# The bonus diagonal of a chunked linear-attention kernel: a masked copy on VectorE in place of a product on GpSimd, with new order lists

## The chip, the cores and the metric

The kernel runs on one core of a Trainium2 chip. The metric is the device time of one execution in microseconds (us). The kernel before takes 851.38 us, the median of three runs.

## The reference, cut to what matters

Sixteen sequences of 512 tokens with 256 channels are normalised. From the normalised x comes an attention of the RWKV6 kind, and beside it a feed-forward block with binarised weights, whose result gates the attention's.

```python
mus = einsum('blnr,hnr->blnh', xp, W_x2) + x_bias        # five mixes: r, w, k, v, g
r = (x + delta * mu_r) @ W_r.T                           # w, k, v, g alike
def step(S, xs):
    kv = k_t[..., :, None] * v_t[..., None, :]
    o_t = einsum('bhk,bhkv->bhv', r_t, S + u[None, :, :, None] * kv)   # u is the bonus
    S = exp(w_t)[..., None] * S + kv
...
s = attention(xn);  g = silu(ffn(xn))
return x + s * g
```

The bonus u weighs only what a token reads of itself, so it stands on the diagonal of the attention matrix of a chunk.

## The kernel before, in words

One sequence is worked on at a time in each stage, and three sequences are in flight: A enters (layer norm, mixing, the ranks and projections), F has its attention within chunks computed, K has its output normalised, gated, projected and stored. Each engine has its own program: a prologue `first()`, a `body(A, F, K)` that a loop runs 13 times, and an epilogue `last()`. The order of the steps inside each is a list written out by hand, `do(step, row, ...)`, one list for each engine; semaphores alone tie the engines together, and an engine does nothing out of order.

The attention matrix of a sequence, transposed, is PT: 16 groups (4 chunks of 128 tokens, 4 heads) of 64 columns on 128 partitions. It is filled in this way. `bonus_in` (VectorE) forms r * u * k in zd; `diagonal` (TensorE) sums it over each head into 16 columns of back_ps; `diagonal_out` (VectorE, L1000) copies these 16 columns into p0; `diagonal_in` (GpSimd, L756) writes PT as the product of the identity ident_q and p0, both spread over 128x1024, which puts the diagonal in and zeros everywhere else. Then come six levels. Level l: `expand` (ScalarE, L447) spreads the odd blocks of r into Rx, `level` (TensorE) multiplies into back_ps, `select` (VectorE, L1015) copies the odd blocks of back_ps into PT where a mask says so, and `r_step` (VectorE, L1028) and `k_step` (GpSimd, L722) multiply the decays D into r and k. `level` 0 waits for p0 (`p0_ready`), the later ones for the select before; `select` 0 waits for `diag_done`, the later ones for the select before.

Beside it run, for A: eight pairs of `ffn1` (TensorE into hid_ps), `gelu` (ScalarE, L430, hh in f16 and hf in f32), `h_low` (GpSimd, L729, the difference of the two) and `ffn2`; `mix_rank`, the tanhs `xpw_tanhs` and `xp_tanhs`, `split_xpw` and `split_xp` on VectorE; and five mixes, each `mus` (TensorE), `mix` (VectorE, L952), `mix_sum` (GpSimd, L740) and a projection (`w_rank` and `w_proj`, `r_proj`, `k_proj`, `v_proj`, `g_proj`). `mus` 2 waits for `w_tanh` (ScalarE, L473), which needs the result of `w_rank`. `w_rank` needs the first mix sum. A `ffn1` of pair m needs the gelus up to m-2, since hid_ps has two halves. All matmuls with pairs of this kind are recorded at L1346.

In the prologue the weights are brought in by DMA and worked up: `place_ww2`, `split_wx2`, `alpha_in`, `alpha_out`, `centre_wv`, `scale_gn` and `masks_in` on VectorE (the last writes masks_s and ident_q), the signs and absolute values on ScalarE. `first_loads`, `mix_loads` (six of them) and `loads` are three groups on SyncE's queue, each with one semaphore.

## Time and profile before

| | |
|---|---|
| runs | 851.38, 852.19, 849.20 us |
| profiled execution | 850.88 us, its span 849.1 us |
| TensorE busy | 772.2 us (91%), 8608 matmuls |
| VectorE busy | 670.1 us (79%) |
| ScalarE busy | 663.4 us (78%) |
| GpSimd busy | 528.8 us (62%) |

The span runs from the first to the last instruction; about 1.8 us of the execution lie outside it. PE is TensorE, PEld its weight loads, DVE VectorE, ACT ScalarE, POOL GpSimd, SP SyncE. Busy is the union of an engine's instructions. A matmul's end is modelled, so that of two which follow each other without a gap the recorded times overlap; on the other engines too an instruction begins some 0.05 to 0.1 us before the one ahead of it is recorded as ended.

### The profile page before, as it was taken

The numbers are of one execution on the slowest core, as the hardware profiler recorded it, in microseconds if no ns is written. First come the engines' busy times: TensorE is split into PE (matmuls) and PEld (weight loads), VectorE is DVE, ScalarE is ACT, GpSimd is POOL, SyncE is SP. The second block draws the span as 40 slices with busy tenths as digits, with TensorE's granted clock in tenths as the row PEclk, the third lists the DMA queues.
The fourth block names the chain that finished last, engine by engine and source line by source line (L and its number), as shares of the span: only waits on it lengthen the run. The fifth ranks groups of instructions, "written<-read, shape, count | busy, mean of one in ns | idle before, by whom it ended". The sixth has DMA issues, their size and how long they took to land. (4 is left out here: it accounts for less than half of the span.)

```text
span 849.1 us, 23630 instructions
## 1 busy us (share of the span) xinstructions
PE 772.2 (91%) x8608; PEld 441.1 (52%) x8608; DVE 670.1 (79%) x1173; ACT 663.4 (78%) x1094; POOL 528.8 (62%) x393
## 2 busy tenths in 40 slices
PE   1879999999999999999999999999999999998755
PEld 0334645556464555656465565646455465645443
DVE  4967778878888788888888887898878888887553
ACT  5768787897978789797878879787887979786432
POOL 2657658486675848577575857756584766757321
PEclk9999999999999999999999999999999999999958
DMA  9201012030200203030020303012020302101100
GB/s 328 85 2 51 2 37 66 1 101 0 74 25 18 81 3 96 0 98 1 23 76 7 92 0 99 0 40 59 11 88 0 99 0 63 36 16 59 38 15 25
DMA packets 41115, 40.60 MB, mean 48 GB/s; under 512 B 6400, under 2 KB 39936, under 8 KB 40576
## 3 DMA queue, kind: packets, MB, share of 16 engines
q1 hardware_dynamic: 40512, 36.05, 14.1%
q10 hardware_dynamic: 576, 4.19, 1.2%
q8 instruction: 17, 0.28, 0.1%
q14 instruction: 10, 0.08, 0.0%
HBM read 23.45 MB, written 8.39 MB: 37 GB/s over the span
## 5 line engine op out<-in xcount | busy, mean ns | idle before, releaser
L729 POOL TENSOR_TENSOR hl<-hf,hh 128x512 f16<-128x512 f32 x128 | 153.8, 1206 | 93.2 <-ACT hf L430 91.7
L447 ACT ACTIVATE Rx<-RK 32x256 f32<-32x256 f32 x384 | 160.5, 418 | 14.3 <-PE back_ps L1346 4.9
L740 POOL TENSOR_TENSOR yy<-yt,xnT 128x1024 f32<-128x1024 f32 x80 | 160.4, 2006 | 2.6 <-DVE yt L952 2.5
L952 DVE SCALAR_TENSOR_TENSOR yt<-front_ps,xb_s,delta 128x512 f32<-128x512 f32 x160 | 112.8, 747 | 33.0 <-PE front_ps L1346 30.5
L430 ACT ACTIVATE hh<-hid_ps,b_s,alpha 128x512 f16<-128x512 f32 x128 | 99.3, 775 | 31.4 <-PE hid_ps L1346 24.3
L770 POOL TENSOR_TENSOR rs<-ss,minus_half 128x8 f32<-128x8 f32 x32 | 68.6, 2157 | 81.9 <-DVE ss L1059 81.9
L1015 DVE COPY_PREDICATED PT<-masks_s,back_ps 128x512 f32<-128x512 uint8 x96 | 87.2, 908 | 34.4 <-PE back_ps L1346 32.3
L1346 PE MATMUL hid_ps<-xh,sign 128*128 128x512 f16 x256 | 98.1, 383 | 12.4 <-POOL xl L763 7.8
L1346 PE MATMUL ffn_ps<-hh,sign 128*128 128x512 f16 x256 | 97.9, 382 | 1.3 <-POOL hl L729 1.3
L430 ACT ACTIVATE hf<-hid_ps,b_s,alpha 128x512 f32<-128x512 f32 x128 | 98.7, 771 | 0.0
L1346 PE MATMUL hid_ps<-xl,sign 128*128 128x512 f16 x256 | 98.0, 383 | 0.0
L1346 PE MATMUL ffn_ps<-hl,sign 128*128 128x512 f16 x256 | 97.5, 381 | 0.0
L1346 PEld LDWEIGHTS back_ps<-Rx,RK 64*64 64x64 f32 x3072 | 55.6, 137 | 58.0 <-issue 58.0
L1346 PE MATMUL back_ps<-Rx,RK 64*64 64x64 f32 x3072 | 68.3, 227 | 15.2 <-DVE PT L1015 13.3
L722 POOL TENSOR_TENSOR RK<-RK,D 128x256 f32<-128x256 f32 x80 | 53.9, 674 | 36.8 <-PE back_ps L1346 36.7
L756 POOL TENSOR_TENSOR PT<-ident_q,p 128x1024 f32<-128x1024 f32 x16 | 30.6, 1912 | 62.0 <-DVE p L1000 62.0
L1346 PE MATMUL back_ps<-og,wo_s 128*128 128x512 f32 x128 | 60.7, 619 | 3.3 <-DVE og L1073 3.3
L1028 DVE TENSOR_TENSOR RK<-RK,D 128x256 f32<-128x256 f32 x80 | 54.7, 684 | 7.7 <-ACT Rx L447 7.7
L1346 PE MATMUL front_ps<-wv_s,yy 128*128 128x256 f32 x256 | 58.0, 380 | 2.2 <-issue 1.5
L1346 PE MATMUL front_ps<-yy,wg_s 128*128 128x512 f32 x128 | 57.8, 594 | 1.4 <-ACT vf L498 1.4
L408 ACT ACTIVATE xt<-xt,offset,rstd 128x256 f32<-128x256 f32 x64 | 33.2, 590 | 27.7 <-DVE offset L902 27.7
L1346 PE MATMUL front_ps<-xps,wx_s 128*128 128x512 f16 x160 | 47.5, 378 | 7.3 <-issue 3.0
(119 smaller groups left out, 1536.0 us busy)
## 6 DMA issues: line engine op xcount, KB each, us to landing
xt<-in_x SPq DMA_DIRECT2D x16, 512.0 KB, 4.1
xres<-in_x SPq DMA_DIRECT2D x16, 512.0 KB, 3.8
out_y<-xres SPq DMA_DIRECT2D x16, 512.0 KB, 3.3
xps<-xph SPq DMA_DIRECT2D x128, 32.0 KB, 1.9
xps<-xpl SPq DMA_DIRECT2D x128, 32.0 KB, 1.9
Rx<-in_w_cols ACTq DMA_DIRECT2D x1, 1024.0 KB, 7.2
w_stage<-in_w_rows ACTq DMA_DIRECT2D x1, 1024.0 KB, 10.1
yy<-in_w_cols ACTq DMA_DIRECT2D x1, 1024.0 KB, 12.3
```

The source lines that it names most:

```text
L408: last = act.activation(xt[:, c, :], xt[:, c, :], ACT.Identity, bias=offset[:, c:c + 1], scale=rstd[:, c:c + 1])
L430: act.activation(dst[:, m % 2, :], hid_ps[:, m % 2, :], ACT.Gelu, bias=b1_s[:, m:m + 1], scale=alpha1[:, m:m + 1]).then_inc(done, 1)
L447: last = act.activation(dst, src, ACT.Copy)
L722: pool.tensor_tensor(early, early, decay_of(l, 1), ALU.mult).then_inc(k_upd, 1)
L729: pool.tensor_tensor(hl[:, m % 2, :], hf[:, m % 2, :], hh[:, m % 2, :], ALU.subtract)\
L740: pool.tensor_tensor(yy[:, o % 2, :].rearrange("p (a t) -> p a t", a=HB), yt[:, o % 2, :].rearrange("p (a t) -> p a t", a=HB), xnT[:, :, 1 ...
L756: pool.tensor_tensor(PT[:, :, :], ident_q[:, :].unsqueeze(1).to_broadcast([P, CH, Q]), p0[:, :].unsqueeze(2).to_broadcast([P, CH, Q]), ALU ...
L770: pool.tensor_tensor(rs[:, half], ss[:, half], minus_half[:, half], ALU.pow)\
L952: last = dve.scalar_tensor_tensor(yt[:, o % 2, a * T:(a + 1) * T], front_ps[:, a * T:(a + 1) * T], xb_s[:, a, k:k + 1], delta[:, a, :], AL ...
L1015: dve.copy_predicated(dst, msk, src).then_inc(sel_done, 1)
L1028: dve.tensor_tensor(late, late, decay_of(l, 0), ALU.mult).then_inc(r_upd, 1)
L1346: last = pe.matmul(dst, a, b, start=start and k == 0, stop=stop and k == len(pairs) - 1, skip_group_check=True)
```

## The change

The standing zeros of PT are written once, in the prologue on GpSimd. `diagonal_out`, p0, `p0_ready` and `diagonal_in` go. A new step on VectorE, `diagonal_put`, copies the 16 sums straight from PSUM into PT under the identity as a mask, each spread over its 64 columns; ident_q becomes uint8 for that. `level` 0 waits for `diag_done` (the put) where it waited for `p0_ready`. The lists of all engines are new: steps are moved in the prologue and in the epilogue, some in the body, and the place where the loop's body begins is another on most engines.

```diff
-        ident_q = sb("ident_q", [P, Q], F32)
+        ident_q = sb("ident_q", [P, Q], U8)
...
             pool.memset(xnT[:, :, 0:1], 0.0)
+            pool.memset(PT[:, :, :], 0.0)
             pool.memset(minus_half[:, :], -0.5).then_inc(zeros_ready, 1)
...
-            def diagonal_in(n, p, _):
-
-                once(pool, masks_ready, n)
-                pool.wait_ge(p0_ready, n)
-                wait(pool, o_psum[1], p)
-                pool.tensor_tensor(PT[:, :, :], ident_q[:, :].unsqueeze(1).to_broadcast([P, CH, Q]),
-                                   p0[:, :].unsqueeze(2).to_broadcast([P, CH, Q]), ALU.mult)\
-                    .then_inc(diag_done, 1)
...
-            def diagonal_out(n, p, _):
+            def diagonal_put(n, p, _):
+                once(dve, zeros_ready, n)
+                dve.wait_ge(masks_ready, 1)
                 dve.wait_ge(diag_psum, n)
-                wait(dve, diag_done, p)
-                dve.tensor_copy(p0[:, :].rearrange("p (b g) -> p b g", b=2),
-                                back_ps[:, :].rearrange("p (b x) -> p b x", b=2)[:, :, 0:CH // 2]).then_inc(p0_ready, 1)
+                wait(dve, o_psum[1], p)
+                dst = PT[:, :, :].rearrange("p (b g) m -> p b g m", b=2)
+                src = back_ps[:, :].rearrange("p (b x) -> p b x", b=2)[:, :, 0:CH // 2].unsqueeze(3)\
+                    .to_broadcast([P, 2, CH // 2, Q])
+                msk = ident_q[:, :].unsqueeze(1).unsqueeze(1).to_broadcast([P, 2, CH // 2, Q])
+                dve.copy_predicated(dst, msk, src).then_inc(diag_done, 1)
...
                     pe.wait_ge(rk_taken, n)
-                    pe.wait_ge(p0_ready, n)
+                    pe.wait_ge(diag_done, n)
...
             def body(A, F, K):
+                do(load_residual, K)
                 do(load_x, A)
-                do(load_residual, K)
                 do(stack, A)
                 do(store, K)
```

In the steady state, one period of each list differs as follows. TensorE: `diagonal` F stands ahead of `mus` A 0 and not behind it, `mus` A 0 behind `ffn2` A 0; `ffn2` A 1 stands behind `mus` A 1; `w_rank` stays ahead of `level` 2; `level` 3 stands ahead of `w_proj`; `ffn1` A 5 stands behind `ffn2` A 3 and `ffn1` A 6 ahead of `level` 5, each of them later or earlier by one place in the pair work; `ffn2` A 4 takes the place of `ffn1` A 6. GpSimd: `diagonal_in` goes, `k_step` F 3 and `h_low` A 3 change places. In the epilogue `ffn2` 5 and 7 of the last sequence stand right behind its `updates`.

ScalarE in the loop's body, before: from the gelu of A's pair 1 (hh, hf) over the tanhs (L453 to L463) and the tanh of the gate (L540) to the expansion of level 1 (Rx).

```order
L430 ACTIVATE hh<-hid_ps,b_s,alpha 128x512
L430 ACTIVATE hf<-hid_ps,b_s,alpha 128x512
L290 ISA
L453 ACTIVATE xps<-front_ps 128x512
L455 ACTIVATE xpt<-front_ps 128x512
L290 REGISTER_ALU
L461 ACTIVATE xph<-front_ps 128x512
L463 ACTIVATE xpt<-front_ps 128x512
L540 ACTIVATE gate<-zh 128x1024
L439 REGISTER_ALU
L447 ACTIVATE Rx<-RK 32x8x32 x4
```

The same place in the change; ahead of the first row stands the gelu of pair 0.

```order
L288 ISA
L451 ACTIVATE xps<-front_ps 128x512
L453 ACTIVATE xpt<-front_ps 128x512
L288 REGISTER_ALU
L459 ACTIVATE xph<-front_ps 128x512
L461 ACTIVATE xpt<-front_ps 128x512
L437 REGISTER_ALU
L445 ACTIVATE Rx<-RK 32x8x32 x4
L424 REGISTER_ALU
L428 ACTIVATE hh<-hid_ps,b_s,alpha 128x512
L428 ACTIVATE hf<-hid_ps,b_s,alpha 128x512
```

The gelu of pair 1 has moved from ahead of the tanhs to behind the expansion of level 1, and the gate's tanh has left this stretch for the place behind the gelu of pair 7.

VectorE in the body, before: from the low part of xp (L940) over the products of the decays (L994) and the copy into p to the first mix (yt) and the r step of level 1.

```order
L940 TENSOR_TENSOR xpl<-xpt,xph 128x512
L990 REGISTER_ALU
L994 TENSOR_TENSOR D<-D 128x32
L990 REGISTER_ALU
L994 TENSOR_TENSOR D<-D 128x16
L990 REGISTER_ALU
L994 TENSOR_TENSOR D<-D 128x8
L1000 COPY p<-back_ps 128x16
L949 ISA
L952 SCALAR_TENSOR_TENSOR yt<-front_ps,xb_s,delta 128x512 x2
L1028 TENSOR_TENSOR RK<-RK,D 128x128x2
L1015 COPY_PREDICATED PT<-masks_s,back_ps 128x512
```

The same place in the change:

```order
L926 TENSOR_TENSOR xpl<-xpt,xph 128x512
L992 COPY_PREDICATED PT<-ident_q,back_ps 128x1024
L1019 TENSOR_TENSOR RK<-RK,D 128x128x2
L935 ISA
L938 SCALAR_TENSOR_TENSOR yt<-front_ps,xb_s,delta 128x512 x2
L1006 COPY_PREDICATED PT<-masks_s,back_ps 128x512
```

The put stands where the copy into p stood, the r step of level 1 is ahead of the mix, and the three products of the decays have moved ahead of the r step of level 0.

VectorE at the start of the prologue, in the change: the first sequence's statistics, the parts of wx0, and then the placing of ww2 (L1111) ahead of the shift (L895).

```order
L873 BN_STATS stats<-xt 128x6 x4
L878 BN_AGGR meanvar<-stats 128x2 x4
L882 TENSOR_SCALAR var_eps<-meanvar 128x4
L888 SCALAR_TENSOR_TENSOR offset<-meanvar,rstd 128x4
L1093 CAST wx_h<-wx_f 128x512
L1095 TENSOR_TENSOR wx_l<-wx_f,wx_h 128x512
L1111 COPY ww_z<-ww_f 64x128 x2
L895 TENSOR_TENSOR delta<-xnT 128x1024
```

Before, ww2 was placed between the first and the second mix of this sequence, and `masks_in` between its third mix and the second sequence's statistics; now `masks_in` stands behind `first_mix` of the second sequence, and the statistics ahead of the first sequence's third mix.

## Rows read from the trace of the kernel before

**Rows 1.** The page: busy time, share of the span and instructions of each engine.

```profile
PE 772.2 (91%) x8608; PEld 441.1 (52%) x8608; DVE 670.1 (79%) x1173; ACT 663.4 (78%) x1094; POOL 528.8 (62%) x393
```

**Rows 2.** The windows: stretch, length, busy us per engine, clock, DMA.

```profile
400.00:448.90 48.90, 47.29 (x539) 27.19 (x538) 40.76 (x72) 40.78 (x69) 33.04 (x25) 1.00 0.14 43
...
20.00:57.80 37.80, 30.41 (x115) 13.77 (x116) 29.37 (x43) 26.06 (x38) 22.29 (x15) 0.95 0.20 61
...
47.58:50.99 3.41, 3.23 (x4) 1.33 (x5) 1.04 (x2) 0.00 (x0) 2.98 (x2) 0.50 0.00 0
```

**Rows 3.** The waits of TensorE: waiting tile and releaser, us, count, longest.

```profile
PE back_ps L1346 <- DVE PT L1015: 13.3, 20, 1.6
```

**Rows 4.** The timeline of TensorE in one period: start, length, operation, wait.

```profile
416.76 0.69 PE L1346 MATMUL back_ps<-Rx,RK 64*64 64x64 f32 x32
...
422.86 0.69 PE L1346 MATMUL back_ps<-Rx,RK 64*64 64x64 f32 x32 [0.55 <-DVE PT L1015]
423.73 0.59 PE L1346 MATMUL front_ps<-xps,wx_s 128*128 128x512 f16 x2 [0.18 <-issue]
...
427.51 1.98 PE L1346 MATMUL front_ps<-yy,wr_s 128*128 128x512 f32 x4
```

**Rows 5.** The timeline of VectorE, same stretch.

```profile
414.87 0.69 DVE L940 TENSOR_TENSOR xpl<-xpt,xph 128x512 f16<-128x512 f32 x1 [0.30 <-ACT xpt L463]
415.48 0.59 DVE L994 TENSOR_TENSOR D<-D 128x32 f32<-128x32 f32 x3
...
417.49 0.93 DVE L1028 TENSOR_TENSOR RK<-RK,D 128x256 f32<-128x256 f32 x1
...
421.08 0.42 DVE L1028 TENSOR_TENSOR RK<-RK,D 128x256 f32<-128x256 f32 x1
421.42 1.29 DVE L1015 COPY_PREDICATED PT<-masks_s,back_ps 128x512 f32<-128x512 uint8 x1
```

**Rows 6.** The timeline of ScalarE, same stretch.

```profile
414.43 1.06 ACT L540 ACTIVATE gate<-zh 128x1024 f32<-128x1024 f32 x1
415.38 1.76 ACT L447 ACTIVATE Rx<-RK 32x256 f32<-32x256 f32 x4
417.17 0.78 ACT L430 ACTIVATE hh<-hid_ps,b_s,alpha 128x512 f16<-128x512 f32 x1
...
418.51 1.67 ACT L447 ACTIVATE Rx<-RK 32x256 f32<-32x256 f32 x4
...
423.25 0.38 ACT L473 ACTIVATE wt<-front_ps 128x256 f32<-128x256 f32 x1
```

**Rows 7.** The timeline of GpSimd, same stretch.

```profile
416.24 1.90 POOL L756 TENSOR_TENSOR PT<-ident_q,p 128x1024 f32<-128x1024 f32 x1 [3.59 <-DVE p L1000]
418.10 1.03 POOL L722 TENSOR_TENSOR RK<-RK,dF 128x256 f32<-128x256 f32 x1
419.09 1.99 POOL L740 TENSOR_TENSOR yy<-yt,xnT 128x1024 f32<-128x1024 f32 x1
...
422.06 1.15 POOL L729 TENSOR_TENSOR hl<-hf,hh 128x512 f16<-128x512 f32 x1
```

**Rows 8.** Groups by form, and the masked copies of PT: count, shortest/median/longest ns.

```profile
L961 DVE SCALAR_TENSOR_TENSOR sg<-tg,front_ps 128x1024 f32<-128x1024 f32 x16 | 19.4, 1214 | 0.0
...
L1015 DVE COPY_PREDICATED PT<-masks_s,back_ps x96: 693/720/1332, 73.6 to 816.0; 128x512 f32<-128x512 uint8 x96
```

**Rows 9.** The head: the DMA of b_s, and SyncE's, VectorE's and TensorE's timelines.

```profile
b_s<-in_b SPq DMA_DIRECT2D x1, 4.0 KB, 11.1
...
5.11 0.52 SPq L366 DMA_DIRECT2D b_s<-in_b  x1
...
14.45 1.23 DVE L909 TENSOR_TENSOR delta<-xnT 128x1024 f32<-128x1024 f32 x1 [5.61 <-ACT xnT L415]
...
43.96 1.41 DVE L887 BATCH_NORM_STATS2 stats<-xt 128x6 f32<-128x256 f32 x4
...
47.76 3.57 PE L1346 MATMUL front_ps<-yy,wk_s 128*128 128x512 f32 x4 [3.12 <-DVE yt L952]
```

More of the change, by code:

```diff
@@ L875, in last @@
                 do(k_step, ROWZ, 5)
+                do(h_low, ROWZ, 6)
                 do(h_low, ROWZ, 7)
@@ L1267, in body @@
                 do(y0_low, A)
+                do(decays, F, range(4, 7))
                 do(r_step, F, 0)
@@ L1295, in last @@
                 do(spread, ROWY)
-                do(z_silu, ROWY)
+                do(decays, ROWZ, range(1, 4))
                 do(bonus_in, ROWZ)
@@ L1639, in first @@
                 do(ffn2, ROW1, 4)
+                do(ffn1, ROW1, 7)
                 do(ffn2, ROW1, 5)
@@ L1654, in first @@
                 do(o_proj, ROW0, 0)
+                do(s_transpose, ROW0, 1)
                 do(mix_rank, ROW2)
-                do(s_transpose, ROW0, 1)
                 do(s_transpose, ROW0, 0)
-                do(ffn2, ROW2, 0)
                 do(ffn1, ROW2, 2)
                 do(diagonal, ROW1)
-                do(level, ROW1, 0)
-                do(mus, ROW2, 0)
-                do(ffn1, ROW2, 3)
-                do(ffn2, ROW2, 1)
-                do(ffn1, ROW2, 4)
-                do(mus, ROW2, 1)
-                do(level, ROW1, 1)
-                do(w_rank, ROW2)
-                do(level, ROW1, 2)
-                do(mus, ROW2, 2)
-                do(ffn2, ROW2, 2)
-                do(ffn1, ROW2, 5)
-                do(w_proj, ROW2)
-                do(level, ROW1, 3)
-                do(r_proj, ROW2)
-                do(level, ROW1, 4)
-            def body(A, F, K):
+            def body(A, F, K):
+                do(ffn2, F, 0)
+                do(mus, F, 0)
+                do(level, K, 0)
+                do(ffn1, F, 3)
+                do(mus, F, 1)
+                do(ffn2, F, 1)
+                do(level, K, 1)
+                do(ffn1, F, 4)
+                do(w_rank, F)
+                do(level, K, 2)
+                do(mus, F, 2)
+                do(ffn2, F, 2)
+                do(level, K, 3)
+                do(w_proj, F)
+                do(r_proj, F)
+                do(level, K, 4)
                 do(ffn2, F, 3)
+                do(ffn1, F, 5)
                 do(mus, F, 3)
-                do(ffn2, F, 4)
+                do(ffn1, F, 6)
                 do(level, K, 5)
@@ L1684, in body @@
                 do(k_transpose, K)
-                do(ffn1, F, 6)
+                do(ffn2, F, 4)
                 do(mus, F, 4)
@@ L1707, in body @@
                 do(ffn1, A, 2)
-                do(mus, A, 0)
                 do(diagonal, F)
-                do(ffn2, A, 0)
-                do(level, F, 0)
-                do(ffn2, A, 1)
-                do(ffn1, A, 3)
-                do(mus, A, 1)
-                do(ffn1, A, 4)
-                do(level, F, 1)
-                do(w_rank, A)
-                do(level, F, 2)
-                do(mus, A, 2)
-                do(ffn2, A, 2)
-                do(ffn1, A, 5)
-                do(w_proj, A)
-                do(level, F, 3)
-                do(r_proj, A)
-                do(level, F, 4)
-            def last():
+            def last():
+                do(ffn2, ROWZ, 0)
+                do(mus, ROWZ, 0)
+                do(level, ROWY, 0)
+                do(ffn1, ROWZ, 3)
+                do(mus, ROWZ, 1)
+                do(ffn2, ROWZ, 1)
+                do(level, ROWY, 1)
+                do(ffn1, ROWZ, 4)
+                do(w_rank, ROWZ)
+                do(level, ROWY, 2)
+                do(mus, ROWZ, 2)
+                do(ffn2, ROWZ, 2)
+                do(level, ROWY, 3)
+                do(w_proj, ROWZ)
+                do(ffn1, ROWZ, 5)
+                do(r_proj, ROWZ)
+                do(level, ROWY, 4)
                 do(mus, ROWZ, 3)
@@ L1739, in last @@
                 do(attend, ROWY, 1)
+                do(ffn1, ROWZ, 7)
                 do(g_proj, ROWZ)
@@ L1749, in last @@
                 do(level, ROWZ, 0)
-                do(ffn1, ROWZ, 7)
-                do(ffn2, ROWZ, 5)
                 do(level, ROWZ, 1)
@@ L1758, in last @@
                 do(updates, ROWZ)
+                do(ffn2, ROWZ, 5)
                 do(ffn2, ROWZ, 6)
+                do(ffn2, ROWZ, 7)
                 do(attend_states, ROWZ)
```

290 lines of the change are left out of this document (140 added, 150 removed).

## The prediction, on record before the changed kernel ran

> **What bounds the kernel now.** I read the busy shares first: TensorE is busy for 91% of the span, no other engine for more than 79% [rows 1]. The windows say where the rest lies: over one period of the loop, 48.90 us, TensorE works 47.29 us at the full clock, while the first sequence, from 20 to 57.8, holds only 30.41 us of work in 37.8 [rows 2]. So the loop is a chain of dense TensorE work with small holes, and a change gains or loses there only what it does to the holes. The list of TensorE's waits names the largest: 13.3 us in 20 waits for the masked copies into PT [rows 3]. The timelines of the four engines over the middle of one period show how tight it is: level 2 waits for the second masked copy (421.42 + 1.29 = 422.71, level 2 at 422.86), and the next mixing matmul starts 0.10 us after ScalarE's wt (423.25 + 0.38; 423.73) [rows 4 to 6]. Two chains thus end together: VectorE's from 415.5, and ScalarE's from 414.43, which has no pause up to wt. I write A for the sequence that enters, F for the one whose attention runs, and walk the new order through this period with the durations and offsets of these rows.
>
> **The put itself.** It replaces a copy of 16 elements and GpSimd's product (1.90 us [rows 7]) by one VectorE copy of 1024 elements per partition under a mask, source in PSUM. A VectorE operation of that length with a PSUM source takes 1.21 us [rows 8]; that is the lower bound. A masked copy of half the length takes 1.29 us at level 1, where it writes in runs of two elements [rows 5], but 0.72 in the middle of all 96 [rows 8]; so 2.6 is the upper bound. The put writes runs of 64, nearest to the fast ones, and I take 1.24 (1.15 to the next start). It starts when the low split at 414.87 is through, 415.5, and ends at 416.75. Level 0 now waits for it and not for the small copy: 416.9 against 416.76. That is cheap, because one mixing matmul pair was moved in front of it. On VectorE the three small decay products and the copy go (0.7 from 415.48), and the r step of level 1, 0.85 with the product beside it, takes 0.34; so the first select starts at 418.3, where it does now. Nothing is won or lost up to here.
>
> **The lock.** The r steps read two SBUF tensors. One of 256 elements takes 0.42 us at 421.08, but 0.93 at 417.49, where it runs over GpSimd's product (416.24 + 1.90 = 418.14) and ends 0.28 after it [rows 5, 7]. So an r step that comes while GpSimd works stands until GpSimd's instruction is done, and then needs 0.28. The Trainium skill has this rule (SBUF — State Buffer, the section "SBUF: two separate sides"): whichever of a two-input VectorE operation and a GpSimd operation starts first holds the pair for its whole length. The trace agrees, with 0.28 us behind the release; with the full 0.42 there the sum would be 13 x 0.14 = 1.8 us higher. It speaks for the put, which frees the r step of level 1, and against the new order, as follows.
>
> **ScalarE's order.** Before the first expansion of F it drops the gate's tanh (0.95, 414.43 to 415.38) and takes in the second gelu pair of A (1.34, by 417.17 to 418.51) [rows 6]. Its pause before 412 is no place for that pair any more. So the chain to wt is 0.39 longer: wt would start at 423.64. The pair's second half ends at 417.6, and GpSimd's h_low of it (1.15) stands ahead of the k step of level 0 (0.99 to the next start) and the first mix sum: 417.7 + 1.15 + 0.99 = 419.8, and the sum (1.99) ends at 421.8, against 419.09 + 1.99 = 421.08 now [rows 7]. Removing the 1.90 us product has gained GpSimd nothing here. Who waits: w_rank, which would start at 421.9, behind the sum; and by the lock the r step of level 2, which still comes at 421.04, stands until 421.8 and ends at 422.1. The second select then ends at 423.3, level 2 starts at 423.45 (422.86 now), the third expansion starts at 422.2 and takes 1.70, wt (0.38) ends at 424.3, and the mixing matmul starts at 424.4 against 423.73: 0.65 late. Behind it level 3 and w_proj run ahead of the sixth ffn1, and w_proj waits 0.1 for its yt; r_proj starts at 427.5, as now [rows 4], but with a ffn1 (0.86) still to do. At k_proj the work done is equal again and the lag is about 0.7 us. Nothing later in the period has slack: TensorE is dense, and VectorE's states come behind the same matmuls. Thirteen periods stand in the loop: 13 x 0.73 = **+9.5 us**.
>
> **The head.** VectorE now places ww2 before it shifts the first sequence, and that needs the six mixing loads, the last of which lands at 5.11 + 11.1 = 16.2 us; the shift, now at 14.45, starts at 16.7: everything is 2.3 later [rows 9]. Against that, the copies of the masks no longer stand ahead of the second sequence's statistics, to which VectorE comes at 43.96 and behind which k_proj waits 3.12 us; that wait also gave the half clock, 1.2 GHz, from 47.58 to 50.99 [rows 2, 9], so k_proj took 3.57 us in place of 1.8. It would start at 47.45 and end at 49.25: 2 us ahead. Of the second sequence I find slightly less, as the masks' copies and the put now stand before its ranks: **-1.5 us**, between -4 and +2. The new zero of PT is written while the first x is on its way, and costs nothing. The order of the DMAs puts the load of x behind that of the residual; it would land about 1 us before its statistics: free, cost up to 1 us a period if the two transfers crowd each other.
>
> **The tail.** The last sequence has the put on its path in place of a product: about -0.3; two ffn2 blocks moved behind its updates give +0.3 at the half clock that already stands there. Zero, up to 2 either way by where the clock rises.
>
> **The sum.** 9.5 - 1.5 + 0 = +8. The profiled execution took 850.88 us, 0.5 under the median of the runs, 851.38; against its own time that is 858.9, and I say **858.5 us**.
>
> **The rivals.**
> (1) The lock does not decide the r step of level 2, because the mix sum starts a little earlier or gives way. For it: at 421.08 an r step starts just as a mix sum ends, so 0.7 us decide. Then only ScalarE's 0.39 stands: 13 x 0.42 = 5.5, with the head +4: about 855.
> (2) The put runs at the slow rate, 2.4. Then VectorE's chain, 1.15 longer, passes the lock and level 2 starts near 424.0, 0.5 later than above: 13 x 1.2 = 15.6, less 1.5: 865. Against it: its runs are long. The Trainium skill says on its page SBUF — State Buffer (section "Door 1: The DMA port swizzle") that SBUF has lines of 16 bytes, four fp32 elements, and that leaving a line early costs; the trace agrees, 1.29 for runs of two [rows 5] and 0.72 for the median, whose runs are of four and more [rows 8], and by it the put takes the fast rate.
> (3) Faster. The wait for the masked copies (0.55 us a period before level 2, part of the 13.3) goes, since VectorE loses the r step's stall and w_rank fills the gap, and ScalarE's longer chain is covered by the same gap. Condition: wt ends by 423.2, for which the expansions or gelus would have to start 0.4 earlier than I find. Then 13 x -0.5 = -6.5, with the head -8: 843; with half of it and no head, 848. From the trace: the r step's 0.5 is truly gained; against it, ScalarE has no pause in the whole chain.
> (4) All of it cancels: period unchanged, head -1.5: 849.5.
> That the change does not do what it says is not seen: each sequence rewrites every masked place, and the diagonal by the put.
>
> **How the numbers follow.** This case with its own spread (0.5 to 1.0 a period, head and tail) 0.40; (1) 0.18; (2) 0.07; (3) 0.20; (4) 0.15. A measurement of this kernel tells 0.3%, 2.6 us. Faster by more: 0.22 ((3) and the low edge of (4)). Within: 0.16. Slower: 0.62. My own case alone spans 854 to 864; the range reaches to (2) and through (4) to the weak form of (3): 847 to 865.5.
>
> **What would show it.** In the new trace: the put at about 1.24 us, and TensorE's level 0 waiting some 0.3 us for it; the r step of level 1 at 0.42 and the one of level 2 near 1.0 with a mix sum of GpSimd beside it; the gelu pair between the first expansion and the next pair; the mixing matmul behind level 2 waiting 0.3 us for wt; a period near 49.6 us; k_proj of the first sequence starting near 47.5 without half clock. A period of 48.9 or less would prove the walk through ScalarE wrong, a put of 2 us or more the first term, a shift of the first sequence before 16 us the head.

## The result, and the profile after

The changed kernel takes 858.33 us (median of 6 runs, 857.95 to 859.07), the kernel before 850.96 (6 runs): a ratio of 1.009, 95% interval 1.0077 to 1.0103. The forecast was 858.5. The total came out as forecast, but its three terms did not. Both profiled executions can be cut at the start of the transposes of a sequence's x on TensorE (the first row of hid_ps<-ident_s of each sequence); the forecast's terms are these stretches, and the spans differ by 7.4 us:

| stretch | before | after | difference | forecast |
|---|---|---|---|---|
| start to the third sequence's x transpose | 103.28 | 104.13 | +0.85 | -1.5 |
| from there to the last sequence's (13 periods) | 636.41 | 641.93 | +5.52 | +9.5 |
| from there to the end | 109.4 | 110.4 | +1.0 | 0 |

The first line of the page and one period of the loop in the windows of the changed kernel answer to [rows 1, 2]. The period is 49.38 us where it was 48.90, with 47.48 us of TensorE in it where there were 47.29; GpSimd has lost its product. From the fourth sequence on all periods are 0.34 to 0.51 longer; the first of the thirteen is 0.14 shorter (49.37 for 49.51), so that the sum is 5.5 and not 13 x 0.48.

```profile
PE 774.5 (90%) x8608; PEld 441.7 (52%) x8608; DVE 670.7 (78%) x1173; ACT 663.5 (77%) x1094; POOL 496.6 (58%) x378
```

```profile
400.40:449.78 49.38, 47.48 (x542) 27.29 (x539) 40.78 (x73) 40.84 (x68) 30.90 (x23) 1.00 0.14 42
```

In TensorE's list of waits, the wait for the masked copies (now line 1006) went from 13.3 us [rows 3] to 12.4, and the put (line 992) has a wait of its own, all of it in the head and the tail and none in the loop's steady periods (it begins at 69.61, 124.13, 765.81 and 810.41):

```profile
PE back_ps L1337 <- DVE PT L1006: 12.4, 19, 1.6
...
PE back_ps L1337 <- DVE PT L992: 3.5, 4, 1.6
```

The timelines of TensorE, VectorE, ScalarE and GpSimd in the same part of a period as [rows 4 to 7]. This period begins at 400.40, that of the rows before at 397.38, so 3.02 must be taken off a time here to compare it.

```profile
417.94 0.64 PE L1337 MATMUL back_ps<-ones_s,zd 64*64 64x2 f32 x32 [0.31 <-DVE xres L1077]
...
420.15 0.69 PE L1337 MATMUL back_ps<-Rx,RK 64*64 64x64 f32 x32
...
424.91 1.08 PE L1337 MATMUL front_ps<-yy,ww_s 128*64 128x256 f32 x8 [0.16 <-POOL yy L739]
426.41 0.69 PE L1337 MATMUL back_ps<-Rx,RK 64*64 64x64 f32 x32 [0.42 <-DVE PT L1006]
427.28 0.59 PE L1337 MATMUL front_ps<-xps,wx_s 128*128 128x512 f16 x2 [0.17 <-issue]
```

```profile
418.70 1.31 DVE L992 COPY_PREDICATED PT<-ident_q,back_ps 128x1024 f32<-128x1024 uint8 x1
419.90 0.42 DVE L1019 TENSOR_TENSOR RK<-RK,D 128x256 f32<-128x256 f32 x1
...
421.54 1.33 DVE L1006 COPY_PREDICATED PT<-masks_s,back_ps 128x512 f32<-128x512 uint8 x1
...
423.96 1.09 DVE L1019 TENSOR_TENSOR RK<-RK,D 128x256 f32<-128x256 f32 x1
424.97 1.30 DVE L1006 COPY_PREDICATED PT<-masks_s,back_ps 128x512 f32<-128x512 uint8 x1
```

```profile
417.56 1.74 ACT L445 ACTIVATE Rx<-RK 32x256 f32<-32x256 f32 x4
...
420.66 0.78 ACT L428 ACTIVATE hh<-hid_ps,b_s,alpha 128x512 f16<-128x512 f32 x1
...
424.37 0.77 ACT L428 ACTIVATE hf<-hid_ps,b_s,alpha 128x512 f32<-128x512 f32 x1
425.08 1.70 ACT L445 ACTIVATE Rx<-RK 32x256 f32<-32x256 f32 x4
426.80 0.38 ACT L471 ACTIVATE wt<-front_ps 128x256 f32<-128x256 f32 x1
```

```profile
420.85 1.16 POOL L728 TENSOR_TENSOR hl<-hf,hh 128x512 f16<-128x512 f32 x1 [5.46 <-ACT hf L428]
421.96 0.85 POOL L721 TENSOR_TENSOR RK<-RK,dF 128x256 f32<-128x256 f32 x1
422.77 2.00 POOL L739 TENSOR_TENSOR yy<-yt,xnT 128x1024 f32<-128x1024 f32 x1
```

The reader should see: the put takes 1.31 (1.20 to the next start); level 0 starts 0.14 behind its recorded end. The r step of level 1 (419.90) is at its free 0.42, that of level 2 (423.96) takes 1.09, over GpSimd's mix sum (422.77 + 2.00 = 424.77), and ends 0.28 behind it. The low split of A's second gelu pair stands ahead of the k step, as forecast, and w_rank waits for the sum (424.91). Level 2 starts at 426.41, less 3.02: 423.39 (forecast 423.45). The mixing matmul starts at 424.26 (forecast 424.4, before 423.73): 0.53 late. By the end of the period 0.48 of it is left. But look at ScalarE: its third expansion starts at 425.08, and the last gelu ahead of it starts at 424.37, and a gelu here takes 0.67 to the next start: it is through at 425.04. Whether the standing r step matters at all is not to be seen from this; an experiment decides it below.

The head, after, to be held against [rows 9]: TensorE's k_proj of the first sequence; VectorE placing ww2 and shifting; and in the second sequence VectorE and GpSimd.

```profile
47.06 1.98 PE L1337 MATMUL front_ps<-yy,wk_s 128*128 128x512 f32 x4 [0.64 <-DVE yt L938]
```

```profile
15.44 0.46 DVE L1111 COPY ww_z<-ww_f 64x128 f32<-64x128 f32 x2 [6.61 <-DMA b_s<-in_b]
15.92 1.23 DVE L895 TENSOR_TENSOR delta<-xnT 128x1024 f32<-128x1024 f32 x1
...
60.62 2.04 DVE L1087 CAST masks_s<-sgt 64x192 uint8<-64x192 f32 x1
...
79.68 2.28 DVE L1019 TENSOR_TENSOR RK<-RK,D 128x256 f32<-128x256 f32 x1 [0.88 <-ACT Rx L445]
...
83.72 2.10 DVE L1019 TENSOR_TENSOR RK<-RK,D 128x256 f32<-128x256 f32 x1 [0.44 <-ACT Rx L445]
```

```profile
79.68 2.00 POOL L739 TENSOR_TENSOR yy<-yt,xnT 128x1024 f32<-128x1024 f32 x1
...
83.55 1.99 POOL L739 TENSOR_TENSOR yy<-yt,xnT 128x1024 f32<-128x1024 f32 x1
```

k_proj starts at 47.06 and takes 1.98 in place of 3.57: the first sequence wins its 2.1 us (45.47 from x transpose to x transpose, 47.55 before). The second gives 3.1 back (48.64 for 45.50). The masks' cast stands 2.04 us in front of its ranks, and two r steps stand 2.28 and 2.10 us, each for a mix sum of GpSimd that starts in the same instant as they do or just before.

How the head divides differs from one execution to the next, since the shift waits for the DMA of b_s to land. e2, e3, e4, e6 and e7 below have the same steps up to there (e2 with the product): their shift starts between 16.34 and 18.63, their first sequence takes 45.5 to 47.9 us and their second 46.8 to 48.7, and in four of the five no r step takes more than 1.39 us. The sum is steadier: the third sequence's x transpose starts at 103.5 to 105.1 in these six executions, and at 102.4 to 103.3 in the four of the kernels with the old prologue (before, e1, e5, e9). So the new prologue is the dearer one, by 1.4 us in the mean.

### The profile page after: what moved, and what is told of

Same layout as the page of the kernel before. It is cut to its first block, busy times and chain, and to the rows that moved or that the text cites. A ratio compares the mean times of both kernels' runs of the same rounds, so it can differ in the third digit from the quotient of the medians.

```text
span 856.5 us, 23626 instructions
## 1 busy us (share of the span) xinstructions
PE 774.5 (90%) x8608; PEld 441.7 (52%) x8608; DVE 670.7 (78%) x1173; ACT 663.5 (77%) x1094; POOL 496.6 (58%) x378
## 4 chain that ended last, share of the span: by engine, by line
PE 67%; DVE 15%; issue 9%; ACT 6%; DMA 2%; SPq 1%; DVEq 0%; POOL 0%; POOLq 0%; ACTq 0%
PE front_ps L1337 26%; PE back_ps L1337 19%; PE ffn_ps L1337 9%; PE hid_ps L1337 8%; DVE PT L1006 4%; DVE yt L938 3%; DVE RK L1019 3%; PE hid_ps L1347 2%; PE back_ps L1551 2%; DVE xres L1077 1%; DMA b_s<-in_b 1%; DVE xpl L926 1%; ACT xps L451 1%; ACT Rx L445 1%; ACT xpt L453 1%
## 5 line engine op out<-in xcount | busy, mean ns | idle before, releaser
L728 POOL TENSOR_TENSOR hl<-hf,hh 128x512 f16<-128x512 f32 x128 | 150.5, 1180 | 177.6 <-ACT hf L428 177.6
L760 POOL TENSOR_TENSOR rs<-ss,minus_half 128x8 f32<-128x8 f32 x32 | 70.5, 2217 | 78.7 <-DVE ss L1050 78.7
L1337 PE MATMUL back_ps<-Rx,RK 64*64 64x64 f32 x3072 | 69.3, 230 | 16.8 <-DVE PT L1006 12.4
L721 POOL TENSOR_TENSOR RK<-RK,D 128x256 f32<-128x256 f32 x80 | 56.1, 701 | 40.0 <-PE back_ps L1337 38.6
L1019 DVE TENSOR_TENSOR RK<-RK,D 128x256 f32<-128x256 f32 x80 | 48.6, 608 | 10.0 <-ACT Rx L445 10.0
L1337 PEld LDWEIGHTS front_ps<-wv_s,yy 128*128 128x128 f32 x256 | 48.5, 190 | 9.8 <-issue 1.1
L1337 PEld LDWEIGHTS hid_ps<-xh,sign 128*128 128x128 f16 x256 | 24.9, 97 | 47.3 <-ACT sign L542 11.5
```

The source lines that it names most:

```text
L721: pool.tensor_tensor(early, early, decay_of(l, 1), ALU.mult).then_inc(k_upd, 1)
L728: pool.tensor_tensor(hl[:, m % 2, :], hf[:, m % 2, :], hh[:, m % 2, :], ALU.subtract)\
L760: pool.tensor_tensor(rs[:, half], ss[:, half], minus_half[:, half], ALU.pow)\
L1019: dve.tensor_tensor(late, late, decay_of(l, 0), ALU.mult).then_inc(r_upd, 1)
L1337: last = pe.matmul(dst, a, b, start=start and k == 0, stop=stop and k == len(pairs) - 1, skip_group_check=True)
```

## The experiments

Times into the period are counted from the sequence's x transpose, so that kernels can be compared; in the kernel before, the first select starts at 20.96, the second expansion of ScalarE at 21.13, the third at 24.17, level 2 at 25.48, the mixing matmul behind it at 26.35. In the table, the first column is what the first two sequences take together, the second the steady period (mean from the fifth to the last sequence), the third from the last x transpose to the end, all from the profiled execution; the median is of all runs.

| kernel | first two | period | last | median us | ratio, 95% |
|---|---|---|---|---|---|
| before | 93.05 | 48.90 | 109.4 | | |
| the change | 94.11 | 49.38 | 110.4 | 858.3 | 1.0077 to 1.0103 |
| e1 put only | 93.26 | 49.84 | 108.4 | 866.0 | 1.0169 to 1.0203 |
| e2 order only | 94.14 | 51.44 | 110.1 | 883.3 | 1.0363 to 1.0398 |
| e3 two moves of ScalarE undone | 93.51 | 49.38 | 111.2 | 859.2 | 1.0075 to 1.0118 |
| e4 r step, one SBUF source | 93.89 | 49.32 | 111.1 | 858.6 | 1.0070 to 1.0104 |
| e5 put, three moves | 92.31 | 50.39 | 112.7 | 874.3 | 1.0264 to 1.0323 |
| e6 r step, PSUM source | 94.78 | 49.58 | 109.0 | 858.4 | 1.0072 to 1.0130 |
| e7 tail undone | 94.02 | 49.38 | 111.0 | 857.9 | 1.0062 to 1.0122 |
| e8 e5 and masks_in moved | 89.22 | 50.39 | 111.4 | 869.6 | 1.0215 to 1.0273 |
| e9 put, two moves | 92.46 | 49.07 | 107.6 | 854.7 | 1.0040 to 1.0087 |
| e10 early decays, masks_in moved | 89.46 | 49.58 | 108.1 | 858.3 | 1.0078 to 1.0113 |
| e11 before, masks_in moved | 88.09 | 48.90 | 109.2 | 845.9 | 0.9930 to 0.9961 |
| e12 e10, diagonal first | 89.53 | 49.17 | 111.3 | 853.1 | 1.0024 to 1.0049 |

One number ties the loops of this table together. In every steady period the next x transpose starts 22.96 to 23.07 us after ScalarE starts wt; the only exceptions are those periods of e6 that take 49.65, and two of e2. wt follows the third expansion without a pause, 1.70 to 1.72 after that one's start. Into the period, wt starts at 25.86 in the kernel before, 26.41 in the change, 26.03 in e9, 26.14 in e12, 26.29 in most periods of e3, 26.54 in e10, 26.79 in e1, 27.37 in e5 and 28.24 in e2. So a change costs the loop what it costs the start of the third expansion, and the question of each run is what holds that back.

**e1, the put alone.** The kernel before with the put in the place of the copy into p, GpSimd's product gone, all lists as they were.

```diff
-                do(diagonal_out, F)
+                do(diagonal_put, F)
                 do(mix, A, 0)
                 do(r_step, F, 1)
-                do(diagonal_in, F)
-                    pe.wait_ge(p0_ready, n)
+                    pe.wait_ge(diag_done, n)
```

> The kernel before with the put alone: every list as before, the copy into p replaced by the put at its place, GpSimd's product gone, level 0 waiting for the put. VectorE wins the stall of the r step (0.5) and the copy (0.17) and pays 1.2, so its chain to level 2 is 0.5 longer and ScalarE's is unchanged. If the longer of the two chains sets the period: +0.25 to +0.5 us a period (49.15 to 49.4) and 854 to 858 us, tail +1. If the put as such costs nothing and only the new order does: period 48.9, 851 to 852 us.

Measured: period 49.84, 0.94 more, twice what was expected at most. VectorE's timeline shows put, mix and r step of level 1, ScalarE's what came of it (this period begins at 403.21):

```profile
421.84 1.30 DVE L994 COPY_PREDICATED PT<-ident_q,back_ps 128x1024 f32<-128x1024 uint8 x1
423.03 1.40 DVE L940 SCALAR_TENSOR_TENSOR yt<-front_ps,xb_s,delta 128x512 f32<-128x512 f32 x2
424.34 0.86 DVE L1021 TENSOR_TENSOR RK<-RK,D 128x256 f32<-128x256 f32 x1
```

```profile
425.24 1.69 ACT L447 ACTIVATE Rx<-RK 32x256 f32<-32x256 f32 x4 [0.81 <-DVE RK L1021]
```

The second expansion waits 0.81 us for the r step, which the put and the mix hold back, and which still stands for GpSimd, now for its k step of level 0 (0.86; it had 0.93 beside the product), so that the 0.5 that the expectation counted as won did not come. The expansion starts at 22.03 into the period, 0.90 late, and wt with it. I had followed the put to the select and forgotten this reader of the r step. The median lies 3.7 us above the profiled execution (862.3, the fastest of five); that part no profile here explains.

**e2, the order alone.** The changed kernel with the product and the small copy.

```diff
                 do(h_low, F, 1)
+                do(diagonal_in, K)
                 do(k_step, K, 0)
-                do(diagonal_put, F)
+                do(diagonal_out, F)
```

> The changed kernel's order with GpSimd's product as before (put in at the head of its k steps) and the small copy into p. If ScalarE's longer chain sets the period, it stays at 49.4 or rises by up to 0.4, since the r step of level 1, now ahead of the mix, stands for the product until 20.8 into the period; head as in the changed kernel: 857 to 863 us. If the put is what costs, the period is 48.9 and the time 852 us.

Measured: period 51.44 (51.22, but for two longer ones). On GpSimd the second low split stands ahead of the product, as in the kernel before; but its gelu pair now comes late, it waits 5.38 us for it, the product stands behind it, and the first select waits for the product (period from 410.03; GpSimd, then VectorE):

```profile
430.47 1.16 POOL L729 TENSOR_TENSOR hl<-hf,hh 128x512 f16<-128x512 f32 x1 [5.38 <-ACT hf L430]
431.58 1.90 POOL L756 TENSOR_TENSOR PT<-ident_q,p 128x1024 f32<-128x1024 f32 x1
```

```profile
433.57 1.32 DVE L1015 COPY_PREDICATED PT<-masks_s,back_ps 128x512 f32<-128x512 uint8 x1 [2.41 <-issue]
```

So 1.9 us of product do hang on the path here: the expectation had kept in mind what stood behind the product on GpSimd, and not the select. The put in the old order costs 0.94 a period, the new order with the product at this place 2.5, both together 0.48. The 2.5 is not the price of the new order as such: p is copied at 428.28 to 428.45, and in the idle time of GpSimd ahead of the split (until 430.47) the product's 1.90 would have fitted. An order with the product there was not run, so what the new order is worth without the put stays open. The first sequences agree with the changed kernel's (94.1): what the head lost is the order's doing, not the put's (93.26 in e1).

**e3, ScalarE's two moves undone.** In the loop of the changed kernel:

```diff
                 do(gelu, A, 0)
+                do(gelu, A, 1)
                 do(xpw_tanhs, A)
                 do(xp_tanhs, A)
+                do(z_tanh, F)
                 do(expand, F, 1)
-                do(gelu, A, 1)
```

> The changed kernel with two moves of ScalarE undone in the loop: the gate's tanh back ahead of the expansion of level 1, the second gelu pair back behind the first. If the period is longer by ScalarE's work between the last split tanh and wt (1.34 in, 0.95 out): wt 0.4 earlier, period 48.9 to 49.0, 851.5 to 853 us. If VectorE's put or TensorE's order is the cause: period 49.4 as before, 858 us.

Measured: 49.38 again in the mean, but it is a mean of two: eight of the eleven periods take 49.27, three 49.65. In the eight, two other waits have taken the place of most of the 0.4 (period from 400.14; VectorE, then ScalarE):

```profile
418.76 1.30 DVE L992 COPY_PREDICATED PT<-ident_q,back_ps 128x1024 f32<-128x1024 uint8 x1 [0.34 <-PE back_ps L1337]
```

```profile
423.38 0.78 ACT L428 ACTIVATE hh<-hid_ps,b_s,alpha 128x512 f16<-128x512 f32 x1 [0.35 <-issue]
```

The gelu pair at its old place makes the tanhs and, behind them, the last residual 0.33 later; the diagonal needs that residual, and the put waits 0.34 for the diagonal. And the fourth gelu pair waits 0.35, in the new TensorE order until the second ffn2 has freed its buffer (that one's last matmul ends at 423.29). wt gains 0.12 of the 0.42. In the three, the third expansion waits for the r step of level 2 besides (period from 547.93; VectorE, GpSimd, ScalarE):

```profile
571.90 0.98 DVE L1019 TENSOR_TENSOR RK<-RK,D 128x256 f32<-128x256 f32 x1
```

```profile
571.86 0.74 POOL L721 TENSOR_TENSOR RK<-RK,D 128x256 f32<-128x256 f32 x1 [0.19 <-PE back_ps L1337]
```

```profile
572.91 1.69 ACT L445 ACTIVATE Rx<-RK 32x256 f32<-32x256 f32 x4 [0.25 <-DVE RK L1019]
```

r step and k step start within 0.05 us of each other, and either one stands for the other: here the r step takes 0.98 and the k step 0.74, in the eight periods 0.42 and 1.06. With ScalarE's moves undone the lock does reach wt, then, by 0.38 us in these three. Neither of the two expectations holds: ScalarE's two moves cost 0.11, and behind them other waits of the new order stand close.

**e4 and e6, the lock at level 2.** Two ways to free the r step of level 2 in the loop. e4 multiplies by 1.0 with one SBUF source; e6 copies 256 elements of PSUM. Both leave that level's decay out.

```diff
+                if l == 2 and not isinstance(n, int):
+                    dve.tensor_scalar(late, late, 1.0, None, ALU.mult).then_inc(r_upd, 1)
+                    return
                 dve.tensor_tensor(late, late, decay_of(l, 0), ALU.mult).then_inc(r_upd, 1)
```

> The changed kernel whose r step of level 2 reads one SBUF tensor in place of two in the loop (the product with that level's decays is left out), so that it need not wait for GpSimd's mix sum beside it. If the stall of this r step (1.09 in place of 0.42) makes the mixing matmul late, as the prediction says: it shortens the period by 0.2 to 0.3, to 49.1 to 49.2, 854 to 856 us. If ScalarE's chain alone decides, the stall lies beside it: period 49.35 to 49.4, 857.5 to 858.5 us, though level 2 itself starts 0.5 us earlier.

Measured: period 49.32, but the r step still stood for 0.95 of its time. The edit had not taken the wait away, so this run told little. e6 did:

```diff
+                    dve.wait_ge(lev_psum, held(dve, L * p + l))
...
+                    dve.tensor_copy(part, src).then_inc(r_upd, 1)
```

> The changed kernel whose r step of level 2 is, in the loop, a copy of 256 elements out of PSUM (the decay product is left out), since the operation with one SBUF tensor still stood for 0.95 beside GpSimd. If an operation with a PSUM source is free of GpSimd: it takes 0.4, and level 2 starts some 0.5 us earlier. The prediction's step says that the mixing matmul and the period then gain 0.2 to 0.3 (49.1 to 49.2, 855 us). The rival, ScalarE's chain alone: the third expansion starts behind its gelu pair at 24.64 into the period in any case, mixing matmul at 26.84, period 49.33 to 49.38, 857.5 to 858.5 us.

VectorE, ScalarE and TensorE of e6 (period from 401.92):

```profile
425.46 0.42 DVE L1024 COPY RK<-back_ps 128x256 f32<-128x256 f32 x1
...
428.25 0.94 DVE L1026 TENSOR_TENSOR RK<-RK,D 128x256 f32<-128x256 f32 x1 [1.14 <-ACT Rx L445]
```

```profile
426.54 1.68 ACT L445 ACTIVATE Rx<-RK 32x256 f32<-32x256 f32 x4
```

```profile
427.43 0.69 PE L1344 MATMUL back_ps<-Rx,RK 64*64 64x64 f32 x32
428.72 0.59 PE L1344 MATMUL front_ps<-xps,wx_s 128*128 128x512 f16 x2 [0.59 <-issue]
```

The r step takes 0.42, level 2 starts 0.50 earlier (25.51 for 26.01), and the third expansion starts at 24.62, for 24.68. wt starts at 26.32, for 26.40, and the mixing matmul at 26.80, for 26.88. So freeing this r step is worth 0.08 us, not the 0.26 of the prediction: ScalarE's gelu pair holds the expansion until then in any case. The r step of level 3 (428.25), which had been free, now stands 0.94 beside GpSimd in most periods, behind wt, which makes them 49.65 where the others take 49.31. A lock that is taken away at one place turns up at another.

**e5 and e8, mending the put.** The put in the old order with three moves in the loop; e8 also moves masks_in in the head.

```diff
+                do(decays, F, range(4, 7))
                 do(r_step, F, 0)
...
-                do(decays, F, range(4, 7))
                 do(diagonal_put, F)
-                do(mix, A, 0)
                 do(r_step, F, 1)
+                do(mix, A, 0)
...
-                do(z_tanh, F)
                 do(expand, F, 1)
+                do(z_tanh, F)
```

> The put with the order of the kernel before and three moves in the loop: the last three decays ahead of the first r step, the r step of level 1 ahead of the mix (as in the changed kernel), and ScalarE's expansion for level 1 ahead of the gate's tanh, so that this r step finds it ready. Theory, from the run with the put alone: what the put costs is the r step of level 1 behind put and mix, for which ScalarE's second expansion waits (22.03 in place of 21.13). Then the put ends at 19.3 into the period, level 0 starts at 19.4 as before, the r step ends at 19.7, the first select starts at 20.96 as before, and the period is 48.9 to 49.0: 850 to 853 us. Rival: 1.2 us more on VectorE has no room in any order: period 49.3 or more, 857 us or more.

Measured: period 50.39, worse than the put alone. VectorE and GpSimd (period from 405.40):

```profile
418.27 2.45 DVE L982 TENSOR_TENSOR D<-D 128x32 f32<-128x32 f32 x3
...
421.70 0.68 DVE L1079 TENSOR_TENSOR xres<-back_ps,xres 128x512 f32<-128x512 f32 x1
```

```profile
417.90 2.57 POOL L730 TENSOR_TENSOR hl<-hf,hh 128x512 f16<-128x512 f32 x2 [5.12 <-ACT hf L430]
```

In the old order GpSimd makes two low splits in a row here (2.57 us). Three small products that take 0.6 us together need 2.45 beside them, so the first residual starts at 16.30 (14.77 before), and diagonal and put are 0.8 late. In the changed kernel the same decays take 0.59: its first gelu pair stands behind the activation that writes zh and comes at 12.3 into the period (10.99 before), so the first low split starts at 13.84 (12.50 before), when the decays are done. The moved second pair is not what buys this, for e3, which moves it back, has the same 0.59.

**e7, the tail.** The changed kernel with the last ffn blocks back among the levels.

```diff
                 do(level, ROWZ, 0)
+                do(ffn1, ROWZ, 7)
+                do(ffn2, ROWZ, 5)
...
                 do(attend, ROWZ, 1)
+                do(ffn2, ROWZ, 7)
```

> The changed kernel with the last ffn blocks of the last sequence back among the levels (the eighth ffn1 and the sixth ffn2 behind level 0, the eighth ffn2 behind the attention). If their move behind the updates is what costs the tail its 1.0 us, by work on the path and an earlier fall of the clock: from the last x transpose to the end 109.3 to 109.7 us in place of 110.4, the half clock begins later, 857 to 857.5 us. If the put behind the diagonal is what costs it: 110.4 and 858.3 us as before.

Measured: 111.0 from the last x transpose to the end, 857.9 us: no gain. And the tail is no fixed number: with the same epilogue the changed kernel has 110.4, e4 111.1, e6 109.0, and the six kernels with the put in the old epilogue (e1, e5, e8, e9, e10, e12) 107.6 to 112.7. The 1.0 us between before and after is smaller than that. The tails differ with TensorE's granted clock: its mean over this stretch is 0.90 in the three shortest (e1, e9, e10: 107.6 to 108.4), 0.88 in the kernel before (109.4), 0.86 in the changed one (110.4), and 0.84 to 0.86 in e3, e4, e7 and e12 (111.0 to 111.3). e5, the longest, has 0.85; e8 (111.4 at 0.88) and e11 (109.2 at 0.86) fit less well. What sets how long the half clock stands there, no run separates.

**e9, the put with two moves.** e1 with the r step ahead of the mix and one TensorE block ahead of level 0:

```diff
                 do(diagonal_put, F)
-                do(mix, A, 0)
                 do(r_step, F, 1)
+                do(mix, A, 0)
...
                 do(ffn2, A, 0)
-                do(level, F, 0)
                 do(ffn2, A, 1)
+                do(level, F, 0)
```

> The put in the order of the kernel before, with two moves alone in the loop: the r step of level 1 ahead of the mix on VectorE, the second ffn2 ahead of level 0 on TensorE. GpSimd's low splits stay where they are, so nothing stands at 12.9 into the period as it did with the decays moved there. Theory: the put costs only what waits behind it. Put 18.6 to 19.8, r step ready at 20.15, level 0 at 20.25 without a wait, first select at 21.5, r step of level 2 at 23.9 to 24.25, third expansion at 24.3 (24.17 before): period 48.9 to 49.05, 850 to 854 us. Rival: 1.2 us on VectorE passes into the period somewhere else: 49.3 or more, 857 us or more.

VectorE and ScalarE (period from 400.29):

```profile
418.93 1.31 DVE L994 COPY_PREDICATED PT<-ident_q,back_ps 128x1024 f32<-128x1024 uint8 x1
420.12 0.42 DVE L1021 TENSOR_TENSOR RK<-RK,D 128x256 f32<-128x256 f32 x1
...
421.76 1.31 DVE L1008 COPY_PREDICATED PT<-masks_s,back_ps 128x512 f32<-128x512 uint8 x1
```

```profile
424.62 1.69 ACT L447 ACTIVATE Rx<-RK 32x256 f32<-32x256 f32 x4
```

Measured: period 49.07, 854.7 us. The second expansion no longer waits for the r step; the first select starts at 21.47, the third expansion at 24.33, 0.16 late, and the period is 0.17 longer. Two moved lines take 0.77 of the put's 0.94 away. The first of them, the r step ahead of the mix, is in the changed kernel too, the second is not; the changed kernel's period is 0.31 longer than this one.

**e10 and e12, the rest of it.** e10 adds the early decays and the expansion ahead of the tanh to the put; e12 has TensorE make the diagonal ahead of the first mixing matmul as well.

```diff
-                do(decays, F, range(1, 4))
                 do(bonus_in, F)
+                do(decays, F, range(1, 7))
...
+                do(diagonal, F)
                 do(mus, A, 0)
-                do(diagonal, F)
```

> The put in the order of the kernel before; in the loop the last three decays follow the first three, early in the period where GpSimd is idle, the r step of level 1 stands ahead of the mix, and the expansion for level 1 ahead of the gate's tanh; in the head masks_in behind the offset of the second norm. Theory: the put starts at 18.1 and level 0 at 19.4 as before, first select at 20.96, period 48.9; with 4 us from the head 846 to 849 us. If the decays make o_gate or the first mix late: period 49.2 or more, 851 us or more.

> The version with the early decays, with one more move in the loop: TensorE makes the diagonal ahead of the first mixing matmul, since the put stood for it until 18.6 into the period (0.42 of wait). Theory: diagonal 17.3 to 17.9, put 18.1 to 19.3, r step of level 1 at 19.65, first select at 21.0, third expansion at 24.2, period 48.9 to 48.95, and with the moved masks_in 843 to 847 us: the put as cheap as the product it replaces, and not cheaper. Rival: the wait only moves (the residual that the diagonal needs, or the first mix of VectorE): period 49.2 or more, 849 us or more.

Measured: e10 49.58, e12 49.17; the theories of both, about 48.9, missed, and their rivals' numbers came. In e10 the put finds VectorE free at 18.1 but waits until 18.60 for the diagonal's PSUM; in e12 it starts at 18.20, the first select at 21.04 (20.96 before), and the third expansion still waits 0.18 for the r step of level 2, which comes behind a mix that waited for TensorE. Level 2 starts at 25.74 (25.48 before), and the period is 0.27 longer. No order tried here brought the put down to the product's 48.90.

**e8 and e11, the head.** masks_in behind the offset of the second norm, in VectorE's idle time; e11 does only this, to the kernel before.

```diff
                 do(mix, ROW0, 2)
-                do(masks_in, ROW0)
                 do(ln_stats_step, ROW1)
                 do(mix, ROW0, 3)
                 do(ln_offset, ROW1)
+                do(masks_in, ROW0)
```

> The version of the first run of this call, with masks_in, in the head, behind the offset of the second sequence's norm, in VectorE's idle time ahead of the last mix. If what delays k_proj in the head is masks_in (5.4 us, most of it standing for GpSimd) ahead of the statistics: k_proj starts 2 to 5 us earlier, without the half clock, and the second sequence takes what it took before (45.6), not the 48.6 of the changed kernel: 847 to 850 us. If the second sequence gives it back, as in the changed kernel: 850 to 853 us.

> The kernel before with masks_in moved in the head behind the offset of the second norm, nothing else. From the run with this move in another version (fourth sequence's x transpose 3 to 4 us earlier, no half clock behind k_proj): period 48.9 unchanged, 846.5 to 848 us, ratio 0.995 to 0.997. If the second sequence gives it back: 851 us.

Measured: e8's first two sequences take 89.2 us where e5's take 92.3; its 869.6 us, where 847 to 850 were expected, are the loop's 50.39. And e11 is at 845.9 us, ratio 0.9946 (0.9930 to 0.9961), faster than both kernels. TensorE and VectorE of e11:

```profile
44.70 1.98 PE L1346 MATMUL front_ps<-yy,wk_s 128*128 128x512 f32 x4 [0.64 <-DVE yt L952]
```

```profile
37.97 1.39 DVE L887 BATCH_NORM_STATS2 stats<-xt 128x6 f32<-128x256 f32 x4
...
44.63 0.24 DVE L1096 CAST masks_s<-sgt 64x192 uint8<-64x192 f32 x1
...
44.99 0.26 DVE L1096 CAST masks_s<-sgt 64x192 uint8<-64x192 f32 x1
```

k_proj starts at 44.70 with a wait of 0.64 where there was one of 3.12 [rows 9], at full clock (1.98 for 3.57), and the two casts take 0.24 and 0.26, since GpSimd idles from 44.20 to 45.58. The second sequence does not give it back (44.98, for 45.50).

## Why the prediction came out, step by step

The total was right to 0.2 us, and that is partly luck: the loop was forecast 4.0 too dear, head and tail together 3.4 too cheap.

- **The put itself**: right. 1.31 for the forecast 1.24 (1.20 to the next start for 1.15), level 0 at 420.15 - 3.02 = 417.13 on the clock of the rows before (forecast 416.9), the r step of level 1 at its free 0.42, the first select at 418.52 (forecast 418.3). These 0.2 us late were not in the sum. The 0.3 us that level 0 was to wait for the put is not there: it starts 0.14 behind the put's end and has no wait in the list.
- **The lock**: the r step of level 2 stood 1.09 us and ended 0.28 behind the mix sum, as forecast. That this makes the third expansion and wt late was wrong. The step that failed is "the third expansion starts at 422.2": the walk put it behind the r step (422.1) and so gave wt 0.26 of lateness beyond ScalarE's own. It started at 422.06 on that clock, right behind the gelu pair, and e6, with the r step out of the way, has wt only 0.08 earlier. ScalarE's pair was through at 425.04 and the r step at 425.05, so the standing cost almost nothing more.
- **ScalarE's order**: the chain to wt is 0.42 longer (9.24 for 8.82; forecast 0.39) and starts 0.11 later, which was not forecast. That gives the 0.53 at the mixing matmul, all of it. "At k_proj the lag is about 0.7" was too much: it is 0.44 there and 0.48 at the end of the period. Thirteen periods gave 5.5 us, the number of rival (1), whose reason (the mix sum comes early or gives way) is not what happened, though its consequence, that ScalarE's part alone stands, is.
- **What this step is a cause of**: that the lateness comes over ScalarE's queue is shown by the walk, by e6 and by the 23.0 us from wt to the end of the period. But the chain's extra length is not a price by itself: e3 takes it away and wins 0.11 in most periods, since the gelu pair then waits for TensorE's new order. Against the old order with the put (e1, +0.94) the new order wins 0.46; against the best order tried (e9, +0.17) it loses 0.31. The prediction called the put free. In the new order it holds nothing back on the way to wt that the trace shows; in the old one it costs 0.94.
- **The head**: the first sequence won 2.1 us, as forecast ("2 us ahead"), and k_proj ran at full clock, as forecast (47.06, for 47.45); in part by luck. The shift started at 15.92, 1.5 later than before and not 2.3, and the prediction had named a shift before 16 us as the sign that its head was wrong; in the other executions with this prologue it came at 16.3 to 18.6, and their first sequences took 45.5 to 47.9 us. "Of the second sequence I find slightly less" was wrong: 3.1 us went there, with r steps of 2.28 and 2.10 and a cast of 2.04 beside GpSimd, and in the other executions 1.3 to 3.2. I had applied the lock to the loop, where I had a timeline to walk along, and not to the second sequence, whose order is its own.
- **The tail**: +1.0 for a forecast of 0, within its range of 2, and within the scatter of tails of the same code (109.0 to 111.1 with this epilogue). It goes with a lower mean clock, 0.86 for 0.88; beyond that its cause stays open.
- **The rivals**: the put at 2.4 us (2) is refuted by its row, the faster loop (3) and the cancelling one (4) by the period.

Open: the profiled executions of e1 and e10 (862.3 and 855.0 us), which the periods explain, are the fastest of their kernels, and the other runs lie 2 to 5 us above them. These had a lower mean granted clock: e1 0.986 in the profiled execution, 0.984 at 864.7, 0.976 to 0.978 at 866.0 to 867.4; e10 0.988, then 0.986 at 858.0, 0.980 at 858.6, 0.978 at 859.1. A lower mean is more time at the half clock; in which stretch, and why, no profile of these runs shows.

## What to carry to other kernels

When an operation grows on one engine, follow each reader of everything queued behind it, not only the one that ends the visible wait: the put's cost ran over a small r step to another engine's expansion, and moving that one step ahead of a mix, with one block of TensorE's moved besides, gave most of it back. When an order was made for one set of operations, test the new operation and the new order apart and together, and when one of the halves comes out badly, look whether a single line's place is the reason: here each alone was worse than the two together, but the order's part hung on where the product stood. Look for one event with a fixed distance to the end of the period (here wt); then every change can be judged by that event alone. And one-time setup is worth a look even in a kernel of 850 us: casts moved past a crowded stretch gave 4.7 us, and this was the only edit here that made the kernel faster than it was before.

## What the runs showed of the hardware

The lock between VectorE and GpSimd is not for operations with two SBUF inputs alone. In e4 a product with a constant, one fp32 tensor of 256 elements from SBUF to SBUF, took 0.95 us beside a mix sum, and the cast of the masks 2.04 us beside GpSimd and 0.24 without it; the copy from PSUM of the same 256 elements took 0.42 (e6). The Trainium skill (SBUF — State Buffer, "SBUF: two separate sides") names operations in a two-port mode beside those with two inputs, which fits. In a chain of small operations the price can fall due again: of the three decay products of e5, which took 2.45 in place of 0.59 us beside two low splits, one took 1.15, one 1.07 and one 0.17.

A copy under a mask went at 1.31 us for 1024 elements in runs of 64, 1.30 for 512 in runs of one or two (levels 0 and 1), 0.70 for 512 in longer runs: 1.3, 2.5 and 1.4 ns an element. Removing a GpSimd instruction of 1.90 us in each of sixteen sequences freed an r step of VectorE (0.93 to 0.42 in the changed order) and made no period of the loop shorter than 48.90: 32 us of busy time less on an engine that was busy for 62%, and a longer kernel.
